# Low parts of the late expert units on GpSimd, one more unit split, and both decay loads of layer 0 issued together

## The edit

Unit 4 joins the split units. The high parts of units 4 to 7 stay with ScalarE, two of them moved into step 1; all low parts from unit 4 on move from VectorE to GpSimd, which makes them in one row behind its other work. The first two high buffers, used by unit 1, are used again for unit 4's two halves, so ScalarE waits there for unit 1's products. In layer 0 a second buffer for the decays lets SyncE issue both loads at once; the first scan then waits for both, and GpSimd ends the layer only behind the second scan, since that buffer lies where layer 1 keeps its block diagonal.

```diff
@@ -1484,11 +1484,11 @@
     AT = (0, 0, 1, 1, 2, 3, 3, 4, 4)
     SECOND = 5
 
-    def __init__(self, nc, sb, sem, ps, turns, conv_x, bt, ct, x_tok, b_tok, dt_tok, cp_tok, da_dram, d_col, y_t, ident, flag):
+    def __init__(self, nc, sb, sem, ps, turns, conv_x, bt, ct, x_tok, b_tok, dt_tok, cp_tok, da_dram, d_col, y_t, ident, flag, second):
         self.nc, self.ps, self.turns, self.conv_x, self.bt, self.ct, self.x_tok, self.b_tok, self.dt_tok, self.cp_tok = (
             nc, ps, turns, conv_x, bt, ct, x_tok, b_tok, dt_tok, cp_tok)
         self.da_dram, self.d_col, self.y_t, self.ident, self.flag = da_dram, d_col, y_t, ident, flag
-        self.delta, self.da = sb("s0_delta", [P, NH0 * Q0]), sb("s0_da", [P, NH0 * Q0])
+        self.delta, self.da = sb("s0_delta", [P, NH0 * Q0]), (sb("s0_da", [P, NH0 * Q0]), second)
         self.m = sb("s0_m", [P, NH0, Q0])
         self.xd, self.xdec = sb("s0_xd", [P, NH0, P0]), sb("s0_xdec", [P, NH0, P0])
         self.state = sb("s0_state", [N0, E0])
@@ -1503,12 +1503,9 @@
         return slice(c * Q0, (c + 1) * Q0)
 
     def load_decays(self, eng, c):
-        eng.dma_start(self.da[:], self.da_dram[c:c + 1].rearrange("c h l -> c (h l)").partition_broadcast(P)).then_inc(self.ld_da, 16)
+        eng.dma_start(self.da[c][:], self.da_dram[c:c + 1].rearrange("c h l -> c (h l)").partition_broadcast(P)).then_inc(self.ld_da, 16)
 
     def act_step(self, act, c, p):
-        if (c, p) == (0, 4):
-            act.wait_ge(self.scanned, 1)
-            self.load_decays(act, 1)
         if (c, p) == (0, 7):
 
             act.wait_ge(self.s_made, 1)
@@ -1552,9 +1549,9 @@
         if p == 0:
 
             dve.wait_ge(self.delta_made, 1)
-            dve.wait_ge(self.ld_da, 16 * (c + 1))
+            dve.wait_ge(self.ld_da, 16 * TT)
             wait_after(dve, self.y_made, c)
-            nc.vector.tensor_tensor_scan(self.m[:].rearrange("p h l -> p (h l)"), self.da[:], self.delta[:], 0.0,
+            nc.vector.tensor_tensor_scan(self.m[:].rearrange("p h l -> p (h l)"), self.da[c][:], self.delta[:], 0.0,
                                          ALU.mult, ALU.add).then_inc(self.scanned, 1)
         if p == 1:
             dve.wait_ge(self.turns.x_copied, c + 1)
@@ -1596,7 +1593,7 @@
         self.loaded, self.w = loaded, w_raw
 
         self.sq_sum = scan.xdec[:].rearrange("p h q -> p (h q)")[:, 0:T]
-        self.sq = scan.da[:].rearrange("p (i t) -> p i t", i=NE0)
+        self.sq = scan.da[0][:].rearrange("p (i t) -> p i t", i=NE0)
         self.std, self.rstd = sb("o0_std", [P, TT]), sb("o0_rstd", [P, TT])
         (self.w_scaled, self.gated, self.squared, self.added, self.sq_sums, self.stds, self.rstds, self.made,
          self.summed) = (sem("o0_" + s) for s in ("w_scaled", "gated", "squared", "added", "sq_sums", "stds", "rstds", "made", "summed"))
@@ -1668,7 +1665,7 @@
     fill = (banks[:, 6], banks[:, 7])
     experts.add_buffers(sb)
     turns = Turns0(nc, sem, fill, conv_x, bt, [(dt, dt_tok), (cp, cp_tok)], DT, x_tok, b_tok, ident)
-    scan = Scan0(nc, sb, sem, fill, turns, conv_x, bt, ct, x_tok, b_tok, dt_tok, cp_tok, k["da0_dram"], k["d0"], y_t, ident, k["flag"])
+    scan = Scan0(nc, sb, sem, fill, turns, conv_x, bt, ct, x_tok, b_tok, dt_tok, cp_tok, k["da0_dram"], k["d0"], y_t, ident, k["flag"], k["second"])
     mixer = Mixer0Out(nc, sb, sem, fill, scan, y_t, gate_s, k["norm0_w"], x_res, k["ones"], k["eps"][:, 1:2], k["w_out0"], k["ld_out0"])
     spread2, summed = sem("spread2"), sem("summed")
     mixer_in, slots = k["left"]
@@ -1694,9 +1691,11 @@
         pool.wait_ge(experts.d_made, 12)
         pool.wait_ge(experts.relued, 12)
         pool.wait_ge(experts.g_made, 12)
+        pool.wait_ge(scan.scanned, 2)
 
     def sync_program(sp):
-        scan.load_decays(sp, 0)
+        for c in range(TT):
+            scan.load_decays(sp, c)
         experts.sp_first(sp, range((experts.DEEP - 1) * experts.PAIRS, experts.DEEP * experts.PAIRS))
         experts.sp(sp, 0, range(experts.DEEP, NS0))
 
@@ -2140,7 +2139,7 @@
 
     NS = X1 // 2
 
-    PARTED = [(0, 1), (1, 1), "x", (0, 5), (1, 5), (0, 6), (1, 6), (0, 7), (1, 7)]
+    PARTED = [(0, 1), (1, 1), "x", (0, 4), (0, 5), (1, 4), (1, 5), (0, 6), (1, 6), (0, 7), (1, 7)]
 
     def __init__(self, nc, sb, sem, io, banks, raw, ld, x_t, w_tok, ident, parts):
         self.nc, self.io, self.ld, self.x_t, self.w_tok, self.ident = nc, io, ld, x_t, w_tok, ident
@@ -2198,6 +2197,9 @@
     def act_part(self, act, n):
         i, s = self.PARTED[n]
         self.wait_loaded(act, s)
+        if s == 4:
+
+            act.wait_ge(self.v_made if i else self.u_made, 2)
         self.nc.scalar.activation(self.w_hi[n], self.raw(s)[:, self.half(i)], ACT.Copy).then_inc(self.his, 1)
 
     def dve_part(self, dve, n):
@@ -2207,6 +2209,16 @@
         dve.wait_ge(self.his, n + 1)
         self.nc.vector.tensor_tensor(self.w_lo[s][:, self.half(i)], self.raw(s)[:, self.half(i)],
                                      self.w_hi[n].bitcast(F32), ALU.subtract).then_inc(self.los, 1)
+
+    def pool_parts(self, pool, first):
+
+        pool.wait_ge(self.los, first)
+        for n in range(first, len(self.PARTED)):
+            i, s = self.PARTED[n]
+            self.wait_loaded(pool, s)
+            pool.wait_ge(self.his, n + 1)
+            self.nc.gpsimd.tensor_tensor(self.w_lo[s][:, self.half(i)], self.raw(s)[:, self.half(i)], self.w_hi[n].bitcast(F32),
+                                         ALU.subtract).then_inc(self.los, 1)
 
     def pe_half(self, pe, i, s, out):
         if (i, s) not in self.PARTED:
@@ -2406,6 +2418,7 @@
         pool.wait_ge(xn_made2, 1)
         mixer.pool_setup(pool)
         mixer.pool_starts(pool)
+        experts.pool_parts(pool, 3)
 
     def tensor_program(pe):
 
@@ -2517,6 +2530,7 @@
             if s <= experts.NS:
                 experts.act_take_g(act, s - 1)
             if s == 1:
+                experts.act_part(act, 4)
                 mixer.act_silu(act, 4)
                 mixer.act_silu(act, 5)
                 for t in range(TT):
@@ -2525,16 +2539,17 @@
             if s + 1 < experts.NS:
                 experts.act_silu(act, s + 1)
             if s == STATES[0]:
-                for n in range(4, 7):
+                for n in range(6, 9):
                     experts.act_part(act, n)
             for b in range(NSUB):
                 if s == STATES[b]:
                     scan.act_state(act, b)
             if s == INSIDE:
-                for n in range(7, len(experts.PARTED)):
+                for n in range(9, len(experts.PARTED)):
                     experts.act_part(act, n)
                 scan.act_inside(act)
             if s == 1:
+                experts.act_part(act, 5)
                 scan.act_start(act)
             if 2 <= s < 2 + NE1:
                 end.act_scale_w(act, s - 2)
@@ -2583,7 +2598,6 @@
         mixer.dve_convolve(dve, *mixer.turns[3])
         experts.dve_gate(dve, 1)
         turns.dve_b(dve)
-        experts.dve_part(dve, 3)
         scan.dve_start(dve)
         for s in range(1, STEPS):
             if s == 1:
@@ -2602,9 +2616,6 @@
             if s == TURN:
                 scan.dve_out(dve)
                 end.dve_gate(dve, scan.y_out, mixer.gate_took)
-            if s == INSIDE:
-                for n in range(4, len(experts.PARTED)):
-                    experts.dve_part(dve, n)
             if PRODUCTS < s and s + 1 < experts.NS:
                 experts.dve_gate(dve, s + 1)
             if s == TURN + 1:
@@ -2664,16 +2675,17 @@
             hi_1 = sb_parts("hi_1", [P, 2, KH * FP1], F32R)
         with ExitStack() as part:
             sb_parts = tiles_in(part, "w1")
-            parted = Experts1.place(5).start
+            parted = Experts1.place(4).start
             sb_parts("below", [P, parted])
-            lo = sb_parts("lo", [P, (Experts1.NS - 5) * W1], F32R)[:]
+            lo = sb_parts("lo", [P, (Experts1.NS - 4) * W1], F32R)[:]
             above = Experts1.place(Experts1.NS - 1).stop + NH1 * Q1 + NE1 * H
             sb_parts("loaded", [P, NH1 * Q1 + NE1 * H])
             halves = 3
             hi = [sb_parts("hi_first", [P, halves, KH * FP1], F32R)]
             sb_parts("others", [P, fifth + Experts0.ROOM // 2 - above - halves * KH * FP1])
             hi.append(sb_parts("hi_second", [P, halves, KH * FP1], F32R))
-            k["w1"] = {"lo": {1: lo_1} | {5 + n: lo[:, n * W1:(n + 1) * W1] for n in range(3)}, "hi": [hi_1[:, 0], hi_1[:, 1], None] + [part[:, n] for part in hi for n in range(halves)], "x": [sb_parts("x_" + s, [P, KH, P], F32R) for s in ("hi", "lo")]}
+            hi_5 = [part[:, n] for part in hi for n in range(halves)]
+            k["w1"] = {"lo": {1: lo_1} | {4 + n: lo[:, n * W1:(n + 1) * W1] for n in range(4)}, "hi": [hi_1[:, 0], hi_1[:, 1], None, hi_1[:, 0], hi_5[0], hi_1[:, 1]] + hi_5[1:], "x": [sb_parts("x_" + s, [P, KH, P], F32R) for s in ("hi", "lo")]}
         k["raw"] = sb("raw", [P, Experts0.DEEP * Experts0.ROOM])[:]
```

(5 more changed lines are left out.)

## The program it belongs to

```python
# layer 0 mixer: chunked state space scan, 8 heads
dt = softplus(dt + dt_bias); A_d = -exp(A_log) * dt
L = exp(segment_sum(A_d))                 # decays inside a chunk
Y_diag = einsum('bclhn,bcshn,bclsh,bcshp->bclhp', C, B, L, x * dt)
...
# layer 1 experts: 16 experts of width 176, all computed, top 6 weighted
scores = softmax(h @ gate_w.T); topk_w, topk_idx = top_k(scores, 6)
for e in range(16):
    g = h @ w_gate[e].T
    u = h @ w_up[e].T
    y = y + cw[:, e:e+1] * ((silu(g) * u) @ w_down[e].T)
```

## Where the time went without the edit

| what | value |
|---|---|
| median of 3 runs | 240.51 us |
| profiled execution, its time and its span | 241.66 us, 240.0 us |
| spans of cores 0 to 7 | 240.0, 238.5, 237.4, 235.9, 236.8, 236.6, 236.1, 236.2 us |
| busy: PE, DVE, ACT, POOL | 95%, 60%, 55%, 1% |
| chain that ended last | PE 87%, DVE 8%, issue 3%, ACT 1% |
| core 0, PE idle ahead of L1543 ("issue") | 2.1 us |
| second decay load of layer 0: issue, to landing | 129.9 us, 11.2 us |
| core 3, 136 to 145 us: PE busy, clock | 9.00 us, 1.00 |
| POOL memset of 128x2048 (L2012) | 1.82 us |
| DVE scan of layer 1 (L2107) | 4.42 us from 206.20 us |

### One profiled run, no edit

One profiled execution on the slowest core, in us unless ns is written; L12 is line 12 of the kernel. 1 busy time (PEld: TensorE's weight loads), 2 busy tenths in 40 slices (PEclk: granted clock), 3 DMA queues, 4 the chain that ended last, 5 costly groups with the idle time before them and its releaser, 6 DMA issues.

```text
span 240.0 us, 5543 instructions; the slowest of 8 cores (235.9 to 240.0 us)
## 1 busy us (share of the span) xinstructions
PE 228.9 (95%) x2090; PEld 163.1 (68%) x2090; DVE 143.1 (60%) x485; ACT 131.3 (55%) x336; POOL 3.4 (1%) x14
## 2 busy tenths in 40 slices
PE   8899989999999999899999789999998999999994
PEld 8777757787766787556665445656696776569683
DVE  3326777675875369795263307321767899994461
ACT  2437877678667678544332133211669887854240
POOL 1000000000000000000000003000000000000000
PEclk9999999999999999999999979999999999999999
DMA  6999999999140502980699999967799770000000
GB/s 172 288 283 317 282 355 340 336 328 329 65 132 3 188 30 67 277 267 9 212 303 313 323 281 319 303 203 218 267 286 309 290 175 3 0 0 3 4 3 29
DMA packets 13799, 47.45 MB, mean 198 GB/s; under 512 B 1336, under 2 KB 6856, under 8 KB 12744
## 3 DMA queue, kind: packets, MB, share of 16 engines
q1 hardware_dynamic: 13480, 46.45, 61.7%
q10 hardware_dynamic: 288, 0.59, 0.7%
HBM read 46.86 MB, written 0.17 MB: 196 GB/s over the span
## 4 chain that ended last, share of the span: by engine, by line
PE 87%; DVE 8%; issue 3%; ACT 1%; DVEq 0%; ACTq 0%
PE banks L1274 16%; PE banks L1299 7%; PE banks L612 5%; PE banks L621 5%; PE banks L87 5%; PE banks L2214 4%; PE banks L2249 4%; PE banks L665 3%; PE banks L111 3%; PE banks L633 3%; PE banks L1286 2%; PE banks L643 2%; PE banks L2060 2%; PE banks L2069 2%; PE banks L848 2%
## 5 line engine op out<-in xcount | busy, mean ns | idle before, releaser
L1274 PE MATMUL banks<-k_raw,l_kv 128*32 128x256 f32 (+1 forms) x640 | 38.1, 390 | 0.0
L679 ACT ACTIVATE k_raw<-k_raw,at_nb 128x256 f32<-128x256 f32 (+1 forms) x64 | 28.2, 445 | 14.2 <-DVE at_nb L702 14.2
L1274 PEld LDWEIGHTS banks<-k_raw,l_kv 128*32 128x32 f32 x640 | 20.0, 112 | 15.5 <-issue 4.1
L1384 DVE TENSOR_TENSOR x_x_g<-l_kv,banks 128x256 f32<-128x256 f32 x20 | 8.3, 420 | 32.2 <-ACT l_kv L1359 32.2
L1359 ACT ACTIVATE l_kv<-banks 128x256 f32<-128x256 f32 x20 | 7.7, 384 | 27.8 <-PE banks L1274 27.7
L702 DVE CUSTOM_DVE_ANT_0 k_raw<-banks,k_small 128x256 f32<-128x256 f32 (+1 forms) x64 | 18.9, 353 | 5.0 <-PE banks L635 5.0
L1299 PE MATMUL banks<-k_raw,x_x_g_t 128*32 128x256 f32 (+1 forms) x320 | 19.1, 379 | 0.0
L718 DVE COPY at_pt_b<-banks 128x256 f32<-128x256 f32 x16 | 6.8, 425 | 17.0 <-PE banks L653 17.0
L712 DVE TENSOR_SCALAR k_raw<-k_raw,at_ri 128x256 f32<-128x256 f32 (+1 forms) x64 | 16.1, 316 | 0.6
L612 PE MATMUL banks<-at_hn_t,k_raw 128*128 128x256 f32 x64 | 15.3, 382 | 0.6 <-DVE at_pt_b L718 0.6
L1365 ACT ACTIVATE x_x_g_t<-banks 128x512 f32<-128x512 f32 x10 | 6.0, 596 | 16.4 <-PE banks L1286 16.4
(11 more groups left out here) (387 smaller groups left out, 461.6 us busy)
## 6 DMA issues: line engine op xcount, KB each, us to landing
k_raw<-in_x_w SPq DMA_DIRECT2D x32, 768.0 KB, 14.1
k_raw<-in_x_w SPq DMA_DIRECT2D x6, 1088.0 KB, 12.5
k_raw<-in_wq_tiles SPq DMA_DIRECT2D x4, 512.0 KB, 12.1
k_raw<-in_x_w SPq DMA_DIRECT2D x2, 960.0 KB, 12.5
k_raw<-in_wo_tiles SPq DMA_DIRECT2D x3, 512.0 KB, 12.6
k_raw<-in_in_w SPq DMA_DIRECT2D x1, 1344.0 KB, 9.3
k_raw<-in_in_w SPq DMA_DIRECT2D x1, 1160.0 KB, 13.7
k_raw<-in_delta SPq DMA_DIRECT2D x1, 1024.0 KB, 16.3
```

Of the source, the lines that this page charges most:

```text
L679: op = self.nc.scalar.activation(p, p, ACT.Exp, scale=-1.0, bias=self.nb[:, u % 2, n:n + 1], accum_out=self.rs[:, u % 2, n:n + 1])
L1274: mm = self.nc.tensor.matmul(self.ps_uv[u % 2][rows, i * 2 * FS0:(i + 1) * 2 * FS0], self.buf["x"][:, c, first:first + Q1], self.moving(tu ...
```

## Timing with the edit

New time over old: 1.014, so slower.

The changed kernel takes 243.93 us in the median of 6 runs (242.53 to 244.41), the kernel before 240.50 us in runs beside it: a ratio of 1.014, with a 95% interval of 1.0108 to 1.0173. It is 3.4 us slower. The profiled execution took 244.01 us. The spans of its cores 0 to 7 are 242.2, 240.2, 241.6, 241.5, 238.1, 240.4, 239.6 and 238.7 us.

A forecast was written before the change was run, and what follows sets the result against it. The prediction took TensorE to bound layer 1, where savings and delays net to about 0, and took -0.6 us from layer 0's lighter traffic, giving 239.9 us, range 238.2 to 241.3.

The forecast's parts named there:

- GpSimd has over 5 us for each early low part: Layer 1: GpSimd was said to have over 5 us to make each early low part.
- every engine but TensorE has slack: Layer 1: TensorE is busy almost without a gap from 193 us to the end; every other engine has slack.
- the sum for layer 1: Layer 1: net of TensorE work taken off and delays put ahead of it, about 0, between -0.4 and +0.4 us.
- its way to the other side: GpSimd and VectorE collide in SBUF, scan and gates stretch, TensorE waits some 2 us: 242.5 us; slower by over 1% 0.08.
- what the split of unit 4 takes off: Layer 1, TensorE: unit 4's two halves as products of parts take 2.02 us instead of 2.47, 0.45 us less.
- the delay by ScalarE: Layer 1: a 0.78 us high part ahead of two SiLUs, 0.28 us idle there, delays them and TensorE's transposes about 0.4 us.
- A further 0.1 to 0.2 us: Layer 1: possible added cost of another ScalarE high part ahead of the copies that build the block diagonal.
- freeing VectorE buys nothing: Layer 1: 4.5 us of subtractions leaving VectorE in 213 to 219 us lay beside a busy TensorE and gain nothing.
- 0.6 us from layer 0: Layer 0: a 512 KB load leaves the saturated stretch after 130 us; lighter traffic may shorten it, taken as -0.6 us.
- The issue gap of 2.1 us on core 0: Layer 0: TensorE's issue gap on the slowest core; cores without it end 2 to 4 us earlier.

## Review

### Why the prediction was wrong

The prediction was 239.9 us, within 1% of before, with a range up to 241.3; the kernel took 243.93 us, 1.4% more than before.

**The main cause.** Moving the low parts to GpSimd and splitting unit 4 put three GpSimd subtractions into the first step of layer 1 (one without unit 4's split, which does no harm), and two of them run while VectorE is at the products of x and dt. Both engines then read two tensors from SBUF, and VectorE's product stands still until the subtraction ends: 4.04 us for two products instead of 1.28. The gating of unit 2 comes behind them. Before, it had ended 0.42 us ahead of the matmul that needs it (202.70 and 203.12 us); now the products take 2.76 us more, and TensorE stands idle for 2.27 us ahead of unit 3. The run in which the products read x from PSUM, with all of GpSimd's work left in place, took 239.60 us (kernel before beside it: 239.28), with products of 1.29 us and no gap. With the subtractions back on VectorE and unit 4 still split the kernel took 239.56 us (before: 239.86).

**The second part of the loss is TensorE's clock.** On four of eight cores in the profile the granted clock fell after the idle 2.27 us, on core 0 to 0.53 and 0.79 in the next two windows of 2.5 us. From the matmul that turns the cp rows, early in layer 1, to the last down product these four took 44.5 us, three others with the same gap and full clock 43.25, all cores before 40.8. So the gap brings about 2.4 us and the clock 1.3 us more where it falls; the time is that of the slowest core. That a gap causes the fall is argued from the order and not shown by itself: with x read from PSUM there is no gap, and the same windows have full clock; with GpSimd's second subtraction held back until those products were made, the gap (1.63 us) stood some 9 us later and the clock fell behind the new place, to 0.53 to 0.67 from 213 to 217 us, again on four of eight cores. Why four cores kept it stays open. So does how the 3.4 us of the median divide: in one of the six runs the slowest core (242.6 us) had a mean clock of 1.0.

**The step that failed: "GpSimd has over 5 us for each early low part".** This looked only at when TensorE needs the result. It was right as far as it went: no wait of TensorE in the profile is put down to a low part. It did not ask what VectorE does in SBUF meanwhile, and the premise that every engine but TensorE has slack was not checked for VectorE's products of x and dt, whose path had 0.42 us. So the sum for layer 1, from -0.4 to +0.4 us, held no term for this; measured were +2.4 us at full clock and +3.7 us where the clock fell (+0.9 on the one core where only one product was held).

The prediction had the meeting of the two engines as its way to the other side, with 242.5 us and the scan and the gates as victims, and gave slower by over 1% a chance of 0.08. The victims were others: the scan took 4.42 us as before, since it was running when GpSimd came, and the gates took 0.69 us for a pair, as they read one operand from PSUM. A row-by-row look would have found the products of x and dt, the only instructions with two SBUF inputs on TensorE's path just there, 1.3 us long against subtractions that follow one another every 2 us. The Trainium skill, page "SBUF — State Buffer", section "Who interferes with whom", has the rule: a VectorE instruction with two SBUF inputs contends with a GpSimd instruction that reads SBUF, one with at most one SBUF input outside the two-port modes does not, and the order of issue decides which of the two blocks. This case's rows agree on all three: 4.04 us with two inputs, 1.29 us with one, and 3.43 us instead of 1.67 for the GpSimd subtraction that came second.

**Right: what the split of unit 4 takes off.** 0.45 us was forecast. The up half of unit 4 and the gate half of unit 5, which was split already, now take 2.02 us (211.58 to 213.60 us) where they took 2.24 (209.22 to 211.46), so 0.22 us a half, 0.44 us for unit 4's two.

**Right in kind, too large: the delay by ScalarE.** A high part ahead of two SiLUs was to cost TensorE 0.4 us, though the forecast's own figures, 0.78 us of work into 0.28 us of idle time, give 0.50. On core 0 the SiLUs start 4.53 us after the matmul that turns the cp rows instead of 4.23, and the transposes behind them 5.29 us after it instead of 5.10: 0.19 us. A further 0.1 to 0.2 us behind the other high part was forecast too. With x read from PSUM, unit 2's transposes start 0.28 us after the last product of parts ahead of them, where those products follow one another every 0.16 us: 0.12 us, behind ScalarE's delayed copies. In the changed kernel itself the copies behind that high part waited 2.39 us for the products of x and dt, so the 0.16 us ahead of those transposes on cores 1, 2, 4 and 7 can't be put down to ScalarE's work. In the run with x from PSUM the stretch from the cp turn to the last down product is 40.71 us against 40.82: the split and its price nearly cancel, as the forecast said.

**Right: freeing VectorE buys nothing.** With GpSimd making the low parts of units 5, 6 and 7 and nothing else changed, the kernel took 239.87 us against 239.86. (The subtractions that left 213 to 219 us were 4.27 us by their rows, 1.69, 0.89 and 1.69, and not 4.5.)

**Not borne out: 0.6 us from layer 0.** With both decay loads issued together and nothing else changed the kernel took 239.44 us against 239.86, ratio 0.9981 with an interval of 0.9951 to 1.0011. A gain of 0.6 us is inside the interval and so is none. The issue gap of 2.1 us on core 0 was not a property of the kernel before: in the profiles of the other kernels such gaps stand on changing cores, from 0.2 to 1.3 us, and the longest of these in a kernel whose layer 0 is unchanged.

### What to carry to other kernels

Before work is moved to GpSimd, list the VectorE instructions that will run beside it and count their SBUF tensor inputs. Those with two stand still for up to a whole GpSimd instruction, however much idle time the profile shows on GpSimd; put its work beside instructions that read PSUM or one tensor, or feed one operand of the critical instruction from PSUM. A wait that moves GpSimd's work out of one such place can put it into the next: it cured the first collision here and left the kernel at 242.62 us, still 1.1% slower than before.

### What the runs showed of the hardware

- Six VectorE instructions in a row, each with two SBUF inputs, let no GpSimd instruction in between: GpSimd's subtraction started at 195.69 us and ended at 199.12, which is the end of the six (197.57 us) plus 1.55 us, about the 1.67 us that it takes alone. So it did nearly nothing before they had ended. Between the two products of x and dt on core 0 GpSimd did get in; on core 4, where GpSimd's third subtraction came 1.83 us after the start of the products of x and dt against 1.82 us on core 0, VectorE went first and the gap was 0.75 us instead of 2.27. So one collision can fall differently from core to core in one execution.
- The scan of 128x2048 behaves like a product with two inputs: it took 5.47 us instead of 4.42 when a GpSimd subtraction had started just ahead of it, and held GpSimd off when it was first.
- VectorE's product of an SBUF tensor and a PSUM tensor (128x2048) took 2.29 us both with GpSimd idle and beside its subtractions.
